# Fused layer norm, two-part attention scan and expert layer on one core: statistics of two chunks combined, copies and products reordered

**Profile.** The page is one execution under the profiler, slowest core; times in us unless marked ns, Lnnn a source line. Parts: engine busy times, 40 slices in busy tenths (PEclk is TensorE's granted clock), DMA queues, the critical chain, the costliest instruction groups (busy, mean ns, idle before and its releaser), DMA issues.

```text
span 343.0 us, 8121 instructions
## 1 busy us (share of the span) xinstructions
PE 293.6 (86%) x1853; PEld 229.7 (67%) x1853; DVE 267.5 (78%) x921; ACT 248.2 (72%) x555; POOL 236.9 (69%) x370
## 2 busy tenths in 40 slices
PE   7568878998989899897889999999999989999810
PEld 6334455654655566465578999899999988898710
DVE  6899999999999989899673678896775656766540
ACT  2868989899898999989749666777677666666400
POOL 7984276669888777878657778888887745545460
PEclk9989999999999999999978999999999999999965
DMA  7333298626469875544576889868787778774100
GB/s 209 91 99 92 66 249 200 167 75 194 152 187 186 214 231 147 112 122 161 152 257 182 288 277 312 237 222 223 218 243 217 207 226 235 222 221 156 33 16 0
DMA packets 49429, 60.86 MB, mean 177 GB/s; under 512 B 5557, under 2 KB 38095, under 8 KB 49379
## 3 DMA queue, kind: packets, MB, share of 16 engines
q1 hardware_dynamic: 42806, 43.11, 47.7%
q0 software_dynamic: 6368, 16.82, 13.7%
q10 hardware_dynamic: 208, 0.41, 0.3%
HBM read 39.90 MB, written 20.87 MB: 177 GB/s over the span
## 4 chain that ended last, share of the span: by engine, by line
PE 51%; DVE 16%; issue 12%; ACT 6%; POOL 3%; DMA 3%; SPq 3%; ACTq 1%; DVEq 1%; POOLq 0%
PE bank L790 12%; PE bank L817 12%; DVE shared L1192 4%; PE bank L759 3%; PE bank L718 3%; PE bank L721 3%; PE bank L794 3%; PE bank L669 3%; PE bank L692 3%; PE bank L742 3%; ACT shared L1019 2%; PE bank L733 2%; ACT shared L916 2%; DMA x_in<-expert_rows 2%; PE bank L803 2%
## 5 line engine op out<-in xcount | busy, mean ns | idle before, releaser
L591 POOL DMA_INDIRECT out_dram<-shared,ids x71 | 73.1, 1030 | 42.9 <-DVE shared L1645 25.7
L516 POOL DMA_INDIRECT expert_rows<-rows,slots x64 | 65.2, 1019 | 17.5 <-issue 15.6
L817 PE MATMUL bank<-w_all,shared 128*128 x568 | 69.6, 276 | 1.7 <-DVE shared L1442 1.7
L817 PEld LDWEIGHTS bank<-w_all,shared 128*128 128x128 f32 x568 | 66.3, 192 | 2.1 <-issue 2.1
L1011 ACT ACTIVATE shared<-bank,par 128x256 f32<-128x256 f32 x100 | 41.1, 470 | 23.5 <-PE bank L790 23.4
L479 POOL TENSOR_SCALAR zz<-rows,negm,rstd 128x128 f32<-128x128 f32 x64 | 32.1, 511 | 24.9 <-ACT rstd L993 14.0
L790 PE MATMUL bank<-shared,early 128*128 128x256 f32 x200 | 49.0, 389 | 0.3 <-ACT shared L1011 0.3
L1459 DVE TENSOR_TENSOR shared<-bank,b_bc 128x256 f32<-128x256 f32 (+1 forms) x46 | 15.8, 362 | 31.7 <-PE bank L817 22.6
L790 PEld LDWEIGHTS bank<-shared,early 128*128 128x128 f32 x200 | 37.1, 196 | 4.7 <-issue 0.4
L471 POOL TENSOR_SCALAR xh<-x_in,negm,rstd 128x128 f32<-128x128 f32 x64 | 29.5, 471 | 7.0 <-DVE shared L1165 6.6
L1034 ACT ACTIVATE shared<-bank,par 128x256 f32<-128x256 f32 (+1 forms) x46 | 22.6, 513 | 9.9 <-issue 6.4
(11 more groups left out here) (212 smaller groups left out, 676.7 us busy)
## 6 DMA issues: line engine op xcount, KB each, us to landing
early<-in_L_ffn_W_dram SPq DMA_DIRECT2D x25, 256.0 KB
x_in<-expert_rows SPq DMA_DIRECT2D x15, 385.0 KB, 4.1
rows<-in_L_ffn_W_dram SPq DMA_DIRECT2D x21, 256.0 KB
x_in<-in_L_attn_x_dram SPq DMA_DIRECT2D x16, 256.0 KB, 3.5
rows<-gates_rows SPq DMA_DIRECT2D x32, 128.0 KB, 5.6
full<-expert_rows SPq DMA_DIRECT2D x10, 385.0 KB, 4.5
expert_rows<-pad_rows SPq DMA_DIRECT2D x9, 385.0 KB, 9.9
full<-expert_rows SPq DMA_DIRECT2D x11, 192.5 KB, 2.8
```

Source lines behind the costliest of these rows:

```text
L516: pool.indirect_dma_start(rows_dram, bass.IndirectOffsetOnAxis(ap=slots[:, c * CN + t:c * CN + t + 1], axis=0), rows[:, c % RR, t, :], Non ...
L591: pool.indirect_dma_start(out_rows, bass.IndirectOffsetOnAxis(ap=ids[:, u % IR, t:t + 1], axis=0), u_sb[:, k, t, :], None, bounds_check=T - 1,
L817: mm = pe.matmul((ps_q, ps_k)[k][:, t * D:(t + 1) * D], hid[:, k, f, t * P:(t + 1) * P], of_expert(w2_all, e, f * D, (f + 1) * D), start=( ...
```

**Old kernel.**

| what | value |
|---|---|
| median of 3 runs | 346.41 us (344.74 to 346.71) |
| the profiled execution's own time | 344.75 us |
| its span | 343.0 us |
| PE busy | 293.6 us, 86% |
| DVE busy | 267.5 us, 78% |
| ACT busy | 248.2 us, 72% |
| POOL busy | 236.9 us, 69% |
| chain that ended last | PE 51%, DVE 16%, issue 12%, ACT 6%, POOL 3%, DMA 3% |

**Computes.**

```python
h = layernorm(x) * (1 + ca) + sa
x = x + ga * attn(h)
h = layernorm(x) * (1 + cb) + sb
x = x + gb * moe(h)

# attn(x):
K = exp(x @ Wk1.T + bk1);  K_cum = cumsum(K) + 1e-6
S = cumsum(K * x) / K_cum
Q = sigmoid(x @ Wq1.T + bq1)
O_ar = S * Q
E = [0, x[1:] - O_ar[:-1]]
K2 = sigmoid(0.02 * (shift(x) @ Wk2.T + bk2) / sqrt(128))
S2 = cumsum(K2 * E)
Q2 = shift(leaky(Q));  O_ma = S2 * Q2
return (O_ar + O_ma) @ Wproj.T + bproj

# moe(x): every token goes to one of 8 experts (argmax over centroids)
xn = layernorm(x) * ln_g[e] + ln_b[e]
h = relu(xn @ W1[e] + b1[e])          # 128 -> 512
return x + h @ W2[e] + b2[e]          # 512 -> 128
```

**Modification.** Eight things are changed; none alters the result.

1. For chunks 1 to 10 the eight `bn_aggr` of a turn (four tiles of z, four of x) are replaced: two small DVE operations add and subtract the halves that `bn_stats` leaves, ACT squares the difference, and one DVE operation of the next turn makes the variances. The mean stays doubled, and ACT's negation scales by -0.5 there.
2. ACT copies the sum (`sum_of`) before it copies the transposed x (`turned_x`), not behind it.
3. PE issues the products of the residual (L733, L735) before it transposes z, not behind it.
4. On DVE, `z_stats` of tiles 0 and 1 stands ahead of `route(r, 0)`.
5. In the last chunk, the statistics of the first two expert tiles (which wait for their rows to be read back) no longer stand between the scan's operations, but behind `o_ma`; `normalise_tile(0)` is moved behind them. ACT's part of it moves too, behind the loop.
6. At the start PE runs 30 idle transposes ahead of `keys(1)`, and ACT copies the transposed x of chunk 1 before the second tanh of chunk 0, not behind it.
7. For paired blocks ACT signals the relu in two steps (parts 0 and 1, then part 2), and PE's next parts 0 and 1 wait for the first alone. ACT reads the blocks' expert numbers during the full tiles and keeps them in registers.
8. The last, single block has its fourth relu on ACT, not on DVE.

```diff
+        def both(c):
+            return 1 <= c < NC - AHEAD                     # AHEAD = 5
+        def on_dve(j):
+            return NF <= j < NJ - 1
+        def parts_made(j, f):
+            return min(j, NF) + 2 * max(j - NF, 0) + (1 if j < NF or f < 2 else 2)
...
 # PE, keys(n)
-                pe.wait_ge(s_hT, 2 * (n + 1))
                 wait(pe, s_Sc, n)
+                if n == 1:
+                    keep_going(30)
+                pe.wait_ge(s_hT, 2 * (n + 1))
 # PE, loop over chunks
-                if in_a(z):
-                    turn_z(z)
                 if in_a(c):
                     wait(pe, s_x1, c)
...
+                if in_a(z):
+                    turn_z(z)
+                if in_a(c):
                     pe.wait_ge(s_Oar, c + 1)
 # PE, hidden(j) and expert_out(o)
-                wait(pe, b_hidA, j)
+                if j > 0:
+                    pe.wait_ge(b_hidA, parts_made(j - 1, 0))
                 for f in range(FC):
-                    if f == FC - 1:
+                    if f == 2 and j > NF:
+                        pe.wait_ge(b_hidA, parts_made(j - 1, 2))
+                    if f == FC - 1 and on_dve(j):
                         wait(pe, b_hidD, j - NF)
...
-                pe.wait_ge(b_hidA, o + 1)
-                wait(pe, b_hidD, o - NF + 1)
+                pe.wait_ge(b_hidA, parts_made(o, FC - 1))
+                if on_dve(o):
+                    pe.wait_ge(b_hidD, o - NF + 1)
 # ACT
+            def squares(c):
+                act.wait_ge(s_agx, CN * (c + AHEAD) + 1)
+                act.activation(apart[:, :, :], apart[:, :, :], ACT.Square, scale=0.5).then_inc(s_sq, 1)
...
+                if in_a(o) and c < NC - 1:
+                    sum_of(o)
                 if in_a(n) and n != 1:
                     turned_x(n)
...
-                if in_a(o):
-                    sum_of(o)
...
                 if c == -1:
-                    tanhs(0)
+                    tanh_q(0)
                     turned_x(1)
+                    tanh_k2(0)
...
+                if both(c):
+                    squares(c)
...
-                if f == FC - 2:
+                if f == 1 or f == (FC - 2 if on_dve(j) else FC - 1):
                     r.then_inc(b_hidA, 1)
...
-                experts = [expert_of(act, n, t) for t in (range(1) if n < NF else parts(n))]
+                experts = [expert_of(act, n)] if n < NF else of_blocks[FS * (n - NF):FS * (n - NF) + len(parts(n))]
...
             turned_z(NC - 3)
+            rstd_of_tile(0)
+            sum_of(NC - 1)
             rstd_of(NC - 2)
             experts = [norm_of_expert(0)]
-            sum_of(NC - 1)
+            rstd_of_tile(1)
             experts.append(norm_of_expert(1))
             rows_of(NC - 3)
-            rstd_of(NC - 1)
...
                 if j >= NF:
-                    relu_of_blocks(j, now, 2)
+                    for f in range(2, FC - 1 if on_dve(j) else FC):
+                        relu_of_blocks(j, now, f)
+                if j == 0:
+                    rstd_of(NC - 1)
+                    rstd_of_tile(2)
...
+                if NF - NB // FS - 1 <= j:
+                    for b in range(len(of_blocks), min(len(of_blocks) + 2, NB)):
+                        of_blocks.append(expert_of(act, NF + b // FS, b % FS))
 # DVE
+            def halves(c):
+                i = c + AHEAD
+                dve.wait_ge(s_bnx, CN * (i + 1))
+                dve.wait_ge(s_bnz, CN * c)
+                wait(dve, s_agx, CN * i)
+                dve.tensor_tensor(apart[:, :, :], bn[:, :, :, 1], bn[:, :, :, 4], ALU.subtract).then_inc(s_agx, 1)
+                dve.tensor_tensor(mv[:, i, :, :, :], bn[:, :, :, 1:3], bn[:, :, :, 4:6], ALU.add).then_inc(s_agx, 1)
+            def variances(c):
+                i = c + AHEAD
+                dve.wait_ge(s_agx, CN * i + 2)
+                dve.wait_ge(s_sq, c)
+                dve.scalar_tensor_tensor(out=mv[:, i, :, :, 1], in0=mv[:, i, :, :, 1], scalar=1.0 / D,
+                                         in1=apart[:, :, :], op0=ALU.mult, op1=ALU.add).then_inc(s_agx, 2)
...
                     k_sum(q)
+                if both(c - 1):
+                    variances(c - 1)
...
-                if c == NC - 1:
-                    tile_stats(0)
-                    tile_means(0)
                 if in_a(c):
                     error(c)
...
-                if c == NC - 1:
-                    tile_stats(1)
-                    tile_means(1)
...
-                if turn:
-                    route(r, 0)
                 if in_a(o):
                     z_stats(o, 0)
                     z_stats(o, 1)
+                if turn:
+                    route(r, 0)
...
                     o_ma(c)
                 if c == NC - 1:
-                    dve.wait_ge(s_b2, 16)
-                    normalise_tile(0)
+                    tile_stats(0)
+                    tile_means(0)
...
-                    for t in range(CN):
-                        x_means(a, t)
+                    halves(c)
+            tile_stats(1)
+            tile_means(1)
+            dve.wait_ge(s_b2, 16)
+            normalise_tile(0)
             normalise_tile(1)
...
-                if in_b(j) and j >= NF:
+                if on_dve(j):
                     relu_last(j)
```

More of the change, by code:

```diff
@@ L44, in build_block @@
     XR = 8
+    AHEAD = 5
     RR = 8
@@ L157, in build_block @@
         rows = rows_flat[:, :].rearrange("p (k t w) -> p k t w", k=RR, t=CN)
-        xbn = sb("xbn", [P, CN, 6])
-        zbn = sb("zbn", [P, CN, 6])
+        bn = sb("bn", [P, 2, CN, 6])
+        xbn, zbn = bn[:, 0, :, :], bn[:, 1, :, :]
+        apart = sb("apart", [P, 2, CN])
         mv = sb("mv", [P, STEPS, 2, CN, 2])
@@ L240, in build_block @@
         s_bnx = sem("x_bn"); s_agx = sem("x_aggr"); s_vx = sem("x_var_eps"); s_rx = sem("x_rstd"); s_negm = sem("neg_mean")
-        s_bnz = sem("z_bn"); s_agz = sem("z_aggr")
+        s_bnz = sem("z_bn"); s_agz = sem("z_aggr"); s_sq = sem("squares_of_apart")
         s_lnv = sem("ln_var"); s_rstd = sem("rstd_ready")
@@ L275, in in_a, with z_measured @@
             return 0 <= c < NC
+        def both(c):
+            return 1 <= c < NC - AHEAD
+        def z_measured(n):
+            return CN * max(n - (NC - AHEAD - 1), 0)
         def in_b(j):
@@ L305, in landed @@
             return 16 * sum(1 if m < NF else len(parts(m)) for m in range(n % ring, n + 1, ring))
+        def on_dve(j):
+            return NF <= j < NJ - 1
+        def parts_made(j, f):
+            return min(j, NF) + 2 * max(j - NF, 0) + (1 if j < NF or f < 2 else 2)
         def hidden_at(j, f):
-            if j >= NF and f == FC - 1:
+            if on_dve(j) and f == FC - 1:
                 return ps_h[:, 0:FT]
@@ L901, in minus_means @@
                     act.wait_ge(s_negm, 4)
-                act.activation(negm[:, i, kinds, :], mv[:, i, kinds, :, 0], ACT.Copy, scale=-1.0).then_inc(s_negm, 1)
+                act.activation(negm[:, i, kinds, :], mv[:, i, kinds, :, 0], ACT.Copy,
+                               scale=-0.5 if both(i - AHEAD) else -1.0).then_inc(s_negm, 1)
+            def squares(c):
+                act.wait_ge(s_agx, CN * (c + AHEAD) + 1)
+                act.activation(apart[:, :, :], apart[:, :, :], ACT.Square, scale=0.5).then_inc(s_sq, 1)
             def rstd_of(y):
                 i = y + 6
-                act.wait_ge(s_agz, CN * (y + 1))
+                act.wait_ge(s_agz, z_measured(y + 1))
                 minus_means(i, slice(1, 2))
@@ L933, in exps, with tanh_k2 @@
                 act.activation(ps_k[:, :], ps_k[:, :], ACT.Exp, bias=bias[:, 0:1]).then_inc(s_K, 1)
-            def tanhs(q):
+            def tanh_k2(q):
                 act.wait_ge(s_k2p, q + 1)
@@ L938, in tanhs, with tanh_q @@
                                scale=0.5 * MA_K * ISQ).then_inc(s_t2, 1)
+            def tanh_q(q):
                 act.wait_ge(s_qp, q + 1)
@@ L967, in _ @@
                                    scale=2.0).then_inc(s_abs, 1)
-                if in_a(o):
-                    sum_of(o)
                 if in_a(z):
                     turned_z(z)
-                if c == NC - 1:
-                    rstd_of_tile(0)
-                    rstd_of_tile(1)
                 if in_a(q):
@@ L981, in _ @@
                     if in_a(y):
-                        act.wait_ge(s_agz, CN * (y + 1))
+                        wait(act, s_agz, z_measured(y + 1))
                     act.activation(lnv[:, i, kinds, :], mv[:, i, kinds, :, 1], ACT.Ln, bias=epsv[:, :]
@@ L1003, in _ @@
                 if in_a(q) and q > 0:
-                    tanhs(q)
+                    tanh_k2(q)
+                    tanh_q(q)
+                if both(c):
+                    squares(c)
                 if c == -1:
@@ L1015, in relu_of_blocks @@
             def relu_of_blocks(j, experts, f):
-                act.wait_ge(b_l1, FC * j + (2, 2, 3)[f])
+                act.wait_ge(b_l1, FC * j + (2, 2, 3 if on_dve(j) else 4, 4)[f])
```

(25 more changed lines are left out.)

**After the run.** Change in run time: +0.97%.

| | before | after |
|---|---|---|
| median of 18 runs | 345.93 us | 348.49 us |
| lowest to highest | 342.5 to 349.43 us | 346.84 to 350.71 us |
| after to before | | 1.0097, 95% interval 1.0068 to 1.0126 |
| the profiled execution's own time | 344.75 us | 351.38 us |
| its span and granted clock | 343.0 us, 0.964 | 349.7 us, 0.954 |

The kernel became about 1% slower, where 3% less was forecast.

A forecast was written before the change was run, and what follows sets the result against it. All three engines were taken as nearly full in the chunk phase, PE alone as binding the full tiles. Terms: 7 + 3.5 + 3 + 0.3 - 1.3 = 12.5 us off 346.4, about 334, set at 335; range 329 to 341.5 us.

The forecast's parts named there:

- two reorderings: Chunk phase: with the sum copied first, the residual product fills PE's wait before transposing z; 0.4 us a chunk over 14 chunks.
- The step that failed: Chunk phase: PE's 4.2 us idle in six chunks before transposing z can hold the residual product, gaining 0.4 us a chunk.
- The combined statistics: Chunk phase: fewer aggregations on DVE, square in ACT's wait for PE; with the order of route and statistics, 0.1 us a chunk.
- The seam: Between chunks and full tiles: last chunk's work done while the DMA flies, first tile about 6 us after the load; 3.5 us.
- The paired blocks: Paired blocks: split signal and early reads open the loop over ACT; 0.35 us over ten steps, 3 us, DVE close behind.
- The last block: Last, single block at the end of the kernel: a gain of 0.3 us.
- The 30 idle transposes: Start of the kernel, on PE: may cost 1 to 2 us, entered in the sum as 1.3 us lost.
- The rival that the prediction named: Chunk phase: the square makes ACT reload tables, two more 1.3 us loads in ten chunks, 365 us; slower side 0.04.
- The prediction's terms for those other changes: Outside the reorderings: statistics 0.1 us a chunk, seam 3.5, paired blocks 3, last block 0.3, start minus 1.3; 6.9 us together.

**Why the prediction was wrong.**

**Main cause.** The prediction counted on 5.6 us from two reorderings in the chunk phase: ScalarE copies the sum before the turned x, and PE makes the residual product before it transposes z. In fact they lengthened a ring that ScalarE closes. PE's transposes of z now stood behind the sum copy and 1.4 us of products, and ScalarE sat idle 1.2 us in a turn before it could copy the turned z. Before, it had sat idle 0.4 us there and 0.5 us ahead of the turned x, so its idle time in nine turns grew from 7.7 to 11.1 us, and a turn from 10.06 to 10.36 us. Put alone on the kernel before, the two reorderings made it 1.3% slower (350.9 against 345.8 us, interval 0.7 to 2.0%). Taken out of the changed kernel, they left it at 344.0 us instead of 348.5, and a turn at 9.95 us. With only PE's order undone it took 344.6 us and a turn 9.97, so the loss lies in the place of PE's products.

**The step that failed.** The prediction said that with the sum copied first the residual product "can run in that gap", 0.4 us a chunk, from a row in which PE waits 4.2 us in six chunks before it transposes z. That row is a wait of PE for ScalarE, and it was true. The step from it to a gain failed twice. First, the product was not ready to run in the gap: ScalarE reaches the sum only behind two tanhs and the square, so that PE still waits, 1.35 us ahead of the residual product in one turn, against 1.20 us ahead of the transposes before. PE's wait ahead of the transposes (4.2 us in six chunks, now 0) came back on the same engine as 4.5 us ahead of the residual product. Second, nothing was said of who waits for PE's transposes: its two products now lie between the sum and the transposes, and ScalarE pays for them. Instead of 5.6 us gained, the reorderings cost 4.6 us on their own.

**The combined statistics.** They were to save 0.1 us a turn, together with a new order of route and statistics. With the statistics alone put back apart a turn of the changed kernel took 10.50 instead of 10.36 us, and with both reorderings undone and the statistics kept combined it took 9.95 us against 10.06 before. The two readings, 0.14 and 0.11 us, bear out the size; each is the difference of single traces.

**The seam.** From the scan of chunk 13 to the first hidden product 3.5 us were expected to be saved, because the last chunk's scans would no longer stand behind rows that a DMA brings. The mechanism came: the DMA is off the chain there. The gain did not: the seam took 29.9 us instead of 26.8. Two parts can be told apart. Behind the last chunk's scan it was 8.6 us to the first hidden product instead of 7.0. VectorE reached the statistics of the first tiles at 178.8 us, behind the late last chunk, not at the landing of the rows, and then ScalarE made the deviation of tile 1 only behind the norm of tile 0, and VectorE waited 2.0 us for it; making it earlier shortened that part by 0.8 us, with no clear change of the kernel's time. The other part goes with TensorE's clock. The profile has, by stretch, span, busy time and count of each engine, granted clock, DMA share and GB/s; after:

```profile
150.00:160.00 10.00, 9.23 (x54) 5.95 (x52) 8.65 (x26) 8.73 (x17) 8.41 (x12) 1.00 0.36 116
160.00:170.00 10.00, 7.74 (x29) 5.67 (x30) 8.63 (x26) 7.60 (x14) 6.52 (x10) 0.68 0.37 132
170.00:180.00 10.00, 9.66 (x55) 6.81 (x54) 6.89 (x25) 5.42 (x11) 4.66 (x10) 0.81 0.76 237
180.00:190.00 10.00, 7.59 (x41) 6.30 (x40) 4.68 (x28) 6.16 (x20) 5.02 (x9) 0.70 0.40 120
```

PE had been idle for 2.0 us before the clock fell, waiting for the sum, and two pairs of products of the next turn took 2.07 and 1.91 us where the same pairs had taken 1.02 and 1.13 us a turn earlier. The Trainium skill, "TensorE: Matmul & The Clock Gate", Part 1, says that the default state is throttled and activity releases it; the trace agrees as far as it goes, with 0.68 to 0.81 behind the pause and 1.00 in the busy phase before. Two more traces, of kernels whose code is the same up to the last chunk's scan, have the same pause of 2.0 us and different clocks behind it:

| scan of chunk 13 to scan of chunk 15 | granted clock | time |
|---|---|---|
| before | 1.00 | 19.8 us |
| after | 0.76 | 21.3 us |
| the same code, second trace | 0.84 | 20.7 us |
| the same code, third trace | 0.91 | 19.0 us |

So 2.3 us of the seam's length in this trace are its own, and they go with the clock. In the third trace these two turns took 0.8 us less than before; with the 1.6 us more behind the last scan the seam is 0.8 us longer, where 3.5 us less was forecast.

**The paired blocks.** 3 us were expected from splitting ScalarE's signal in two and reading the expert numbers early on ScalarE, since PE's own work is 4.0 us of a step of 4.44. ScalarE did leave the chain; the prediction's half sentence "DVE is close behind" was the whole matter. From the first to the last product with W1 of the blocks it was 46.0 us instead of 45.8: in a step VectorE works 3.2 us and stands 0.7 us ahead of the bias for its own reads of expert numbers, and the chain reaches PE through the reads ahead of its relu, for which PE waited. With those numbers held in registers on VectorE too, the blocks took 43.3 us, the tail 2.9 us less, and the kernel 344.6 instead of 348.5 us.

**The last block and the start.** 0.3 us for the last block did not show: from the last of those products to the end it was 19.7 instead of 19.4 us, and the chain there runs through VectorE. The 30 idle transposes were taken as a loss of 1 to 2 us. Up to the scan of chunk 4 the two traces differ by 0.2 us, but traces of kernels with the transposes lie between 61.8 and 65.4 us there, so their cost is not shown.

**What the rest was worth.** With both reorderings undone and the other changes kept, the kernel ran at 0.9923 of the kernel before (0.9887 to 0.9958), about 2.7 us less. The prediction's terms for those other changes add up to 6.9 us.

**The table loads.** The rival that the prediction named, the square making ScalarE reload its tables, did not come: both lines still have 16 loads of 1.283 us each. The Trainium skill, "ScalarE: Activation LUTs", section "Table sets", says that cheap functions, of which it names relu, copy, identity and abs, stand in every set; the trace shows the same for the square, which is not named there. The Trainium skill, on the same page, section "What ACT_TABLE_LOAD costs", gives about 1283 ns for the load and about 1380 ns for a drain. The trace agrees with the first; of the second it shows nothing: in a turn of after the load starts 0.02 us behind the end of the copy of the turned z ahead of it, and the logarithm starts 0.01 us behind the load. The price of this rival was loose as well: twenty loads more are 25.7 us, which on top of 335 us gives 361, not 365. The prediction gave the slower side 4% and tied it to this rival only, and so missed that the likeliest way to lose time was the reordering itself.

**What to carry to other kernels.**

When three engines are all near 90% busy in a pipelined loop, a wait of one engine is not a gap to be filled: before work is put into it, ask which engine waits for what comes behind that work, and whether that engine has anything else to do. Draw the ring of waits through the turn and add it up in both orders, here sum, turned x and transposes against sum, two products and transposes. When a signal is split to take one engine off a loop, add up the next engine's time with its register reads, which no busy share counts.

**What the runs showed of the hardware.**

- Reads of numbers from memory to registers are in no engine's busy time: the two ahead of a relu on VectorE show as 0.30 and 0.19 us in the chain. With all four of a step moved to a stage bound by PE, the kernel of 348.5 us took 3.9 us less, the tail's 2.9 among them.
- PE had been busy for 9.23 of the 10 us from 150 us on, at a granted clock of 1.00; then it paused for 2.0 us, the clock of the next 10 us was 0.68, and a pair of products of 1.02 us took 2.07 us. Behind the same pause three traces of the same code had a mean clock of 0.76, 0.84 and 0.91 up to the last chunk's scan, and took 21.3, 20.7 and 19.0 us.
- Runs of one and the same kernel, the one before, lay between 342.5 and 349.4 us, a spread of 6.9 us where the change made 2.6 us.
